# An instruction order written by numbers: other places for 29 kinds of work in a transformer layer's attention

## The chip, the cores and the metric

The kernel runs on one core of one Trainium2 chip. The metric is the device time of one execution, in microseconds (us). A core has five engines that each work through a queue of their own in order: TensorE (PE in the profile), VectorE (DVE), ScalarE (ACT), GpSimd (POOL) and SyncE (SP), whose queue here only sends transfers. They wait for each other by semaphores.

## The reference

One layer: attention in a latent space, a layer norm, a mixture of experts (2 of 8), a second layer norm. x has the shape 8 x 1024 x 256, all in float32. The change touches the attention alone:

```python
qkv = x @ c_attn_w.T + c_attn_b
q, k, v = (heads(t) for t in jnp.split(qkv, 3, axis=2))      # 16 heads of 16
q_lat = rope(q @ q2l_w.T + q2l_b)                            # 32 latents per head
k_lat = rope(k @ kv2l_w.T + kv2l_b)
v_lat = v @ kv2l_w.T + kv2l_b
q_for_k = q_lat @ wqk_w.T + wqk_b
att = softmax(causal(einsum('bhql,bhkl->bhqk', q_for_k, k_lat) * L ** -0.5))
y = heads_back(einsum('bhqk,bhkl->bhql', att, v_lat) @ l2o_w.T + l2o_b)
x = layernorm(x + y @ cproj_w.T + cproj_b)
```

## The kernel before, in words

`attention_phase` works on 32 units: unit n is four heads (group g = n % 4) of one batch (b = n // 4). The softmax is taken in two passes. A first pass (S) multiplies q by k for every row to get each row's maximum; the maxima are then put as two more rows (high and low part) beside q, so that the second pass's product comes out with the maximum taken off and ScalarE can take the exp at once.

The work of a unit, by the names in the code (item, engine, line):

- X: load x of a batch (SP L313), cast it and take the rest on VectorE (L553, L555). V: the values of a batch on PE (L416), moved by ScalarE.
- LAT: load the weights lat_w (SP). Uq, Uk: two halves each of q and k, on PE (L427), moved by ScalarE (L496).
- SWAPq, SWAPk: SP sends u with its halves of the rows exchanged to u_rot (L317, L318), for the rope.
- ROPEq, ROPEk: six operations of GpSimd each, in the order cos, sin of the first half, cos of the second, add of the first, sin, add of the second (L634, L637, L642).
- WQ, QL: the product with wqk (PE L433), its high part (ScalarE L502) and low part (VectorE L562). KH, KL: high part of k (ScalarE L507) and low part (VectorE L569), a half each.
- STACKq, STACKk: SP copies the high and low parts to q_stack and k_stack (L328), two parts each, three transfers of 256 KB a part.
- S: 48 products of PE (L445), each followed by a maximum of VectorE (L577, L582). MT, MD: the maxima turned round by PE (L449), parted, and sent by SP to the stacks (L333).
- B: six steps s of four heads h, each two score products on PE (L387), two exps of ScalarE (L488) and in steps 0, 1, 4 and 5 a causal select of GpSimd (L650). PV: products with v (L404). OE: the sums moved to o_sb (ScalarE L522).
- PACK: SP sends the softmax sums and y_T (L340, L343). RCP: the reciprocal (VectorE L594). INV: SP sends it to the chip's memory, waits for the landing and sends it back spread out to inv_rep (L347, L352). Y, for every second unit: y_T times inv_rep on GpSimd (L656); it waits for inv_rep.
- Once per batch: RES and ZB (load x, add the bias on GpSimd L659), C (projection on PE L456, sum and statistics on VectorE), NORM (GpSimd), NX, ZT, G (norm and gate), STORE (SP L361, L363: x1, 1 MB, and the gate's values).

All engines take one common list of items, sorted by a number, their place. An engine does those of the items that concern it, in the list's order. A unit lasts 24 places, B of unit n has the places 24n + 4s + h, and everything else gets its place from the table `PLACES`: (first place relative to 24n, step between its parts).

```python
def put(name, *items):
    first, pace = PLACES[name]
    at.extend((first + pace * i, it) for i, it in enumerate(items))
...
first, width = PLACES["S"]
at += [(first + width * s_share[i], ("S", n) + it) for i, it in enumerate(row_parts)]
...
return [(24 * n + place, it) for place, it in at]
...
items = [it for _, it in sorted((p for n in range(UNITS) for p in unit_items(n)), key=lambda p: p[0])]
```

So while B of unit n runs, S of unit n + 1 and U, rope and stacks of unit n + 2 run too. The table fixes no time; the waits stand in the code, and an engine whose next item isn't ready stands still with all that is behind it. PE's products for S, U, WQ, MT, C, ZT, G and V share a ring of four PSUM banks in list order: each waits until the one four before it is emptied. The scores of B have three banks of their own: a score product waits for the exp three before it. STACKq and STACKk wait for the low parts and for the B that still reads their buffer.

Of the kernel before, what the change touches and what calls it, by code (L numbers as in the profile page):

```python
# [15 lines left out]
B, T, C = 8, 1024, 256  # L16
# [22 lines left out]
def weight_phase(nc, dram, wts, consts, lat_dram):  # L39
# [104 lines left out]

PLACES = {
    "LAT": (-51.75, 0), "Uq": (-50.25, 0.875), "SWAPq": (-49.25, 0), "ROPEq": (-44.25, 0), "WQ": (-41.5, 1.625),
    "QL": (-41, 1.125), "STACKq": (-34.75, 0.875), "Uk": (-43.5, 1), "SWAPk": (-43, 0), "ROPEk": (-36, 0.5),  # L150
# [4 lines left out]


def attention_phase(nc, dram, wts, consts, lat_dram, inv_dram, x1_dram, logits_dram):
# [1204 lines left out]
```

## Time and profile before

| | |
|---|---|
| time, median of 3 runs | 2861.65 us (2858.67 to 2868.06) |
| the profiled execution: time | 2861.65 us |
| its span, first to last instruction | 2859.9 us |
| TensorE's granted clock, mean | 0.837 of 2.4 GHz |
| attention, from about | 60 to 1830 us |
| one batch (four units) of attention | about 215 us |
| busy over the span: PE, DVE, ACT, POOL | 72%, 61%, 46%, 46% |

In the timelines of this profile a row gives start, duration, engine, line, operation, output and input, how many instructions are merged, and in brackets the idle time of the engine before it with what ended that. A row of the waits gives who waited for whom, the sum, the number of times and the longest.

### The profile page before, as it was taken

To read this page: it belongs to the slowest core of one execution; us is meant where nothing else is said; L and a number is where in the kernel's file an instruction comes from. 1 tells how busy PE (TensorE), PEld (TensorE's weight loads), DVE (VectorE), ACT (ScalarE), POOL (GpSimd) and SP (SyncE) were. 2 spreads that over 40 slices of the span, in tenths; PEclk is the share of its full clock that TensorE was granted. 3 is DMA by queue.
4 is the path that set the end of the run, shared out by engine and by line. 5 is a ranking of instruction groups with operands and counts; after the bars stand their busy time and mean duration, and the time that the engine had idled before them with its cause. 6 is when DMAs were issued, how large, how long until landed. Compare 5 with 4: busy or idle time off the path is not lost. (4 is left out here: it accounts for less than half of the span.)

```text
span 2859.9 us, 40717 instructions
## 1 busy us (share of the span) xinstructions
PE 2070.0 (72%) x11695; PEld 1411.8 (49%) x11696; DVE 1752.2 (61%) x4841; ACT 1329.2 (46%) x3188; POOL 1324.5 (46%) x1487
## 2 busy tenths in 40 slices
PE   2588888888888888889889889400099999996000
PEld 2444554554554554555555554200088888885000
DVE  2466575576576576576576574241067777775998
ACT  0154544554555555555555556111067777775112
POOL 1354444354354354454454352157644444443885
PEclk7698998998998998998997998655599999998555
DMA  3767667667567567567667663243022222222453
GB/s 112 107 119 127 100 104 140 97 104 143 96 105 143 96 104 145 98 104 143 98 104 143 97 103 75 47 57 46 4 64 68 68 68 68 68 68 89 145 169 110
DMA packets 189312, 282.09 MB, mean 99 GB/s; under 512 B 52236, under 2 KB 110356, under 8 KB 189100
## 3 DMA queue, kind: packets, MB, share of 16 engines
q1 hardware_dynamic: 172332, 244.79, 45.7%
q0 software_dynamic: 16768, 34.69, 4.3%
q8 instruction: 106, 1.74, 0.3%
q14 instruction: 106, 0.87, 0.1%
HBM read 97.53 MB, written 37.62 MB: 47 GB/s over the span
## 5 line engine op out<-in xcount | busy, mean ns | idle before, releaser
L488 ACT ACTIVATE probs<-scores_T 128x512 f32<-128x512 f32 (+3 forms) x1536 | 660.0, 492 | 426.6 <-PE scores_T L387 424.2
L650 POOL TENSOR_SCALAR_AFFINE_SELECT probs<-probs 128x256 f32<-128x256 f32 x512 | 205.2, 409 | 855.7 <-ACT probs L488 854.9
L445 PE MATMUL ring<-k_stack,q_stack_b 96*128 96x512 f32 (+3 forms) x1024 | 408.0, 445 | 43.5 <-DVE neg_part L577 34.9
L577 DVE TENSOR_REDUCE neg_part<-ring 128x1 f32<-128x512 f32 x512 | 330.9, 680 | 104.5 <-PE ring L445 102.1
L582 DVE CUSTOM_DVE_ANT_0 ring<-ring,mask 128x384 f32<-128x384 f32 (+3 forms) x512 | 240.5, 515 | 243.5 <-PE ring L445 241.4
L387 PE MATMUL scores_T<-q_stack_b,k_stack 98*128 98x512 f32 (+3 forms) x1024 | 336.3, 408 | 34.0 <-ACT probs L488 33.3
L404 PE MATMUL o_ps<-probs,v_ones 128*17 128x512 f32 (+3 forms) x3072 | 357.0, 539 | 0.1
L445 PEld LDWEIGHTS ring<-k_stack,q_stack_b 96*128 96x128 f32 x1024 | 198.4, 205 | 264.5 <-DVE neg_part L577 94.6
L582 DVE CUSTOM_DVE_ANT_0 ring<-ring,mask,neg_part 128x384 f32<-128x384 f32 (+3 forms) x512 | 259.9, 554 | 68.7 <-PE ring L445 67.8
L993 ACT ACTIVATE g<-ht_ps,ln_b,ln_g 128x128 f32<-128x128 f32 x544 | 217.6, 450 | 135.6 <-PE ht_ps L943 135.6
L387 PEld LDWEIGHTS scores_T<-q_stack_b,k_stack 98*128 98x128 f32 x1024 | 200.7, 212 | 92.6 <-ACT probs L488 67.0
L445 PE MATMUL ring<-k_stack,q_stack_a 96*128 96x384 f32 (+3 forms) x512 | 151.9, 362 | 98.7 <-DMA k_stack<-u_rot 97.5
L427 PE MATMUL ring<-x_hi,lat_w 128*128 128x512 f32 x512 | 193.2, 420 | 35.6 <-DVE x_lo L555 29.6
L921 POOL TENSOR_TENSOR h_rstd<-h_ve,minus_half 128x1 f32<-128x1 f32 x136 | 75.7, 556 | 283.8 <-DVE h_ve L1037 283.8
L496 ACT ACTIVATE u<-ring,lat_bias 128x512 f32<-128x512 f32 x128 | 88.4, 690 | 249.6 <-PE ring L427 180.5
L634 POOL TENSOR_TENSOR u<-u,cos 128x512 f32<-128x512 f32 x128 | 165.0, 1289 | 57.0 <-DMA u_rot<-u 56.5
L1020 DVE TENSOR_TENSOR g_lo<-g,g_hi 128x256 fp32r<-128x256 f32 x272 | 115.9, 426 | 101.7 <-ACT g_hi L997 101.5
L777 POOL DMA_INDIRECT token_of_slot<-ids,slot x128 | 137.7, 1076 | 83.3 <-issue 43.3
L914 POOL DMA_INDIRECT x_in<-x,token x136 | 159.2, 1170 | 35.6 <-issue 24.9
L445 PEld LDWEIGHTS ring<-k_stack,q_stack_a 96*128 96x128 f32 x512 | 92.6, 207 | 163.7 <-issue 120.6
L642 POOL TENSOR_TENSOR u<-u,u_rot 128x512 f32<-128x512 f32 x128 | 163.9, 1280 | 9.2
L955 PE MATMUL y_ps<-w_hi,g_hi 128*128 x544 | 165.3, 304 | 0.5 <-issue 0.4
(176 smaller groups left out, 4497.9 us busy)
## 6 DMA issues: line engine op xcount, KB each, us to landing
u_rot<-u SPq DMA_DIRECT2D x128, 256.0 KB, 3.7
k_stack<-u_rot SPq DMA_DIRECT2D x128, 256.0 KB, 6.6
y_rows<-y_out SPq DMA_DIRECT2D x136, 128.0 KB, 2.1
lat_w<-lat_split SPq DMA_DIRECT2D x32, 512.0 KB, 8.1
q_stack_a<-u_rot SPq DMA_DIRECT2D x64, 256.0 KB, 7.6
q_stack_b<-u_rot SPq DMA_DIRECT2D x64, 256.0 KB, 10.3
k_stack<-u SPq DMA_DIRECT2D x64, 256.0 KB, 6.2
x_raw<-in_xT SPq DMA_DIRECT2D x16, 512.0 KB, 5.1
```

Source lines behind the costliest of these rows:

```text
L387: nc.tensor.matmul(sc[(t + j) % 3][:, HALF - w:HALF], k_stack[:, n % 2, h, P * kb:P * kb + P], q_stack[c][:, row_buf(n, c), h, q0 - HALF * ...
L404: last = nc.tensor.matmul(o_ps[32 * h:32 * h + VW, q0 - HALF * c:HALF], v_ones[:, b % 2, kb, HG * g + h, :], probs[:, s % 2, h, cols], sta ...
L427: last = nc.tensor.matmul(out[:], lat_w[:, kc, side, w_, :], a[:, kc, cols], start=i == 0, stop=i == 5)
L445: nc.tensor.matmul(out[:, 0:k1 - k0], q_stack[qb // 4][0:3 * L, row_buf(n, qb // 4), h, P * (qb % 4):P * (qb % 4) + P], k_stack[0:3 * L, n ...
L488: nc.scalar.activation(probs[:, s % 2, h, cols], sc[(t + j) % 3][:, HALF - w:HALF], ACT.Exp).then_inc(exp_done, 1)
L577: nc.vector.tensor_reduce(neg_part[:, n % 2, col], src[:], AX_X, ALU.max, negate=True).then_inc(max_taken, 1)
L582: nc.vector.tensor_tensor_reduce(out=src[:, 0:w], in0=src[:, 0:w], in1=consts["mask"][:, HALF - w:HALF], scale=-1.0, scalar=neg_part[:, n ...
L634: nc.gpsimd.tensor_tensor(u[s][:, cols], u[s][:, cols], consts["cos"][:, cols], ALU.mult).then_inc(cos_done[s], 1)
L642: nc.gpsimd.tensor_tensor(u[s][:, cols], u[s][:, cols], u_rot[s][:, cols], ALU.add).then_inc(rope_done[s], 1)
L650: nc.gpsimd.affine_select(both, both, [[0, 2], [1, P]], ALU.is_ge, zero, base=0, channel_multiplier=-1).then_inc(kept, 1)
L955: nc.tensor.matmul(y_ps[j % 2][:, 0:C], a[j % 2][:, f, :], experts[w][:, bass.ds(e, 1), C * f:C * f + C], start=f == 0 and a is g_hi and w ...
L993: nc.scalar.activation(g[k % 2][:, f, :], ht_ps[k % 2][:, P * f:P * f + P], ACT.Gelu, bias=experts["ln1_b"][:, f, bass.ds(e, 1)], scale=ex ...
```

## The change

It is the table of places alone: 29 of its 32 entries get other numbers (PV, RCP and G keep theirs).

```diff
 PLACES = {
-    "LAT": (-51.75, 0), "Uq": (-50.25, 0.875), "SWAPq": (-49.25, 0), "ROPEq": (-44.25, 0), "WQ": (-41.5, 1.625),
-    "QL": (-41, 1.125), "STACKq": (-34.75, 0.875), "Uk": (-43.5, 1), "SWAPk": (-43, 0), "ROPEk": (-36, 0.5),
-    "KH": (-34.25, 1.75), "KL": (-33.75, 1.125), "STACKk": (-29.75, 6.375), "S": (-27.75, 22.375), "MT": (-4.5, 0),
-    "MD": (-3, 0), "PV": (5, 2), "OE": (11.5, 15.625), "PACK": (27, 0), "RCP": (29.75, 0), "INV": (29.5, 0),
-    "Y": (38, 0), "X": (-60.75, 2), "V": (-24.75, 1.125), "RES": (1.5, 0), "ZB": (9.5, 0), "C": (37.75, 1),
-    "NORM": (45.75, 0), "NX": (52.25, 0.75), "ZT": (53.5, 1.125), "G": (55, 1.125), "STORE": (68.5, 0)}
+    "LAT": (-51, 0), "Uq": (-50.5, 0.875), "SWAPq": (-47.5, 0), "ROPEq": (-45, 0), "WQ": (-41.5, 1.75),
+    "QL": (-41.25, 1.625), "STACKq": (-35, 1.125), "Uk": (-42.75, 0.875), "SWAPk": (-42.25, 0), "ROPEk": (-36, 0.75),
+    "KH": (-34, 1.5), "KL": (-33, 1.375), "STACKk": (-29.25, 7), "S": (-28, 22.375), "MT": (-6, 0), "MD": (-0.5, 0),
+    "PV": (5, 2), "OE": (11.5, 15.875), "PACK": (26.25, 0), "RCP": (29.75, 0), "INV": (31.5, 0), "Y": (36.25, 0),
+    "X": (-60, 1.75), "V": (-22.5, 0.875), "RES": (2, 0), "ZB": (11.5, 0), "C": (37.25, 1), "NORM": (48.25, 0),
+    "NX": (52, 0.625), "ZT": (53, 1.125), "G": (55, 1.125), "STORE": (66.25, 0)}
```

A number matters only where it changes the order within one engine's queue. Sorted out by hand, in the steady state, with B(s,h) for the B of the unit that runs:

| queue | before | after |
|---|---|---|
| SP | STACKk first part, LAT, STORE | STORE, STACKk first part, LAT; all else in the same order |
| POOL | ROPEk: cos sin cos add, Y, sin add | ROPEk: cos, Y, sin cos add sin add |
| POOL | NORM between B(5,1) and B(5,2) | NORM after the next unit's B(0,0) |
| ACT, PE | Uk 1 before B(1,1), Uk 2 before B(1,2) | Uk 1 after B(1,1), Uk 2 after B(1,2), two S products more ahead of it |
| ACT | KH 1 before B(3,2) | KH 1 after B(3,2); KH 2 after B(3,3) in both |
| ACT, PE | MT after B(4,3) | MT before B(4,3) |
| ACT, PE | V between the last unit's B(5,3) and B(0,3) | V between B(0,1) and B(1,1) |
| PE | C, ZT and S | C one S product earlier; a few ZT one or two items earlier; all S a quarter of a place earlier against B |
| DVE | KL 1, KL 2, X | KL 1 two, KL 2 two to three, X two S maxima later; NX up to one item earlier |

## Rows read from the trace of the kernel before

**Rows 1.** The page: TensorE's busy tenths in 40 slices, and the maxima's group.

```profile
PE   2588888888888888889889889400099999996000
...
L582 DVE CUSTOM_DVE_ANT_0 ring<-ring,mask,neg_part 128x384 f32<-128x384 f32 (+3 forms) x512 | 259.9, 554 | 68.7 <-PE ring L445 67.8
```

**Rows 2.** Busy time per engine, granted clock and transfers in one batch's stretch.

```profile
915.00:1130.00 215.00, 186.23 (x1020) 113.83 (x1012) 135.30 (x391) 109.74 (x250) 96.80 (x118) 0.90 0.66 115
```

**Rows 3.** The waits from 200 to 1800 us: who, total us, times, longest.

```profile
PE ring L445 <- DMA k_stack<-u_rot: 73.0, 14, 10.5
...
ACT u_rot L507 <- POOL u L642: 45.1, 14, 5.2
...
PE ring L456 <- POOL y_T L656: 40.8, 7, 6.3
...
DVE x_hi L553 <- DMA x_raw<-in_xT: 23.1, 7, 6.7
```

**Rows 4.** Timelines of ScalarE and TensorE, 903 to 922 us (place A).

```profile
913.10 0.63 ACT L507 ACTIVATE u_rot<-u 128x512 fp32r<-128x512 f32 x1 [2.03 <-POOL u L642]
...
919.47 0.63 ACT L507 ACTIVATE u_rot<-u 128x512 fp32r<-128x512 f32 x1 [3.79 <-POOL u L642]
920.00 1.85 ACT L488 ACTIVATE probs<-scores_T 128x512 f32<-128x512 f32 x4
...
920.64 0.69 PE L387 MATMUL scores_T<-q_stack_b,k_stack 98*128 98x384 f32 x1 [3.23 <-ACT probs L488]
```

**Rows 5.** Timeline of GpSimd, 903 to 922 us (place A).

```profile
909.32 1.27 POOL L637 TENSOR_TENSOR u_rot<-u_rot,sin 128x512 f32<-128x512 f32 x1
...
914.42 2.38 POOL L656 TENSOR_TENSOR y_T<-y_T,inv_rep 128x1024 f32<-128x1024 f32 x1 [1.36 <-DMA inv_rep<-inv_sums]
916.76 1.27 POOL L637 TENSOR_TENSOR u_rot<-u_rot,sin 128x512 f32<-128x512 f32 x1
```

**Rows 6.** Timeline of TensorE at place B, 945 to 984 us.

```profile
951.33 0.40 PE L445 MATMUL ring<-k_stack,q_stack_b 96*128 96x512 f32 x1
...
951.74 0.45 PE L445 MATMUL ring<-k_stack,q_stack_b 96*128 96x512 f32 x1
...
982.42 1.09 PE L445 MATMUL ring<-k_stack,q_stack_a 96*128 96x128 f32 x4 [9.32 <-DMA k_stack<-u_rot]
```

**Rows 7.** Timelines of SP, GpSimd and ScalarE at place C, 998 to 1025 us.

```profile
1003.03 0.51 SPq L317 DMA_DIRECT2D u_rot<-u  x1
...
1018.64 2.34 POOL L656 TENSOR_TENSOR y_T<-y_T,inv_rep 128x1024 f32<-128x1024 f32 x1 [6.28 <-DMA inv_rep<-inv_sums]
...
1023.64 1.09 ACT L488 ACTIVATE probs<-scores_T 128x512 f32<-128x512 f32 x2 [8.80 <-PE scores_T L387]
```

**Rows 8.** Place D, 1060 to 1096 us: timelines, and the store's us to landing.

```profile
1073.69 0.69 DVE L553 CAST x_hi<-x_raw 128x1024 fp32r<-128x1024 f32 x1 [2.99 <-DMA x_raw<-in_xT]
...
1077.35 0.63 SPq L328 DMA_DIRECT2D q_stack_b<-u  x1
...
1087.16 0.55 SPq L328 DMA_DIRECT2D k_stack<-u_rot  x1
...
1095.65 0.50 PE L445 MATMUL ring<-k_stack,q_stack_a 96*128 96x128 f32 x3
...
x<-z SPq DMA_DIRECT2D x1, 1024.0 KB, 9.5
```

**Rows 9.** SP at B; transfers (KB, us to landing) at B, then at C.

```profile
952.24 0.51 SPq L317 DMA_DIRECT2D u_rot<-u  x1
...
957.61 0.64 SPq L328 DMA_DIRECT2D q_stack_a<-u_rot  x1
...
q_stack_b<-u SPq DMA_DIRECT2D x1, 256.0 KB, 18.2
...
k_stack<-u SPq DMA_DIRECT2D x1, 256.0 KB, 11.0
...
k_stack<-u_rot SPq DMA_DIRECT2D x2, 256.0 KB, 5.4
```

## The prediction

> **What bounds the kernel now.** I began with the page's forty slices and its costliest groups [rows 1]. The change touches only the attention stage, slices 2 to 25, where TensorE is 8 to 9 tenths busy. Then I cut that stage into stretches of one batch, which is four units [rows 2]: of 215 us PE is busy 186 us. So PE sets the pace, with 28 to 29 us of holes per batch. The list of waits [rows 3] names what ends the holes, and the timelines, read for PE's gaps above 1.2 us, show that they come back at four places of each batch:
>
> - **Place A**, unit 2 of a batch (the sample is batch 3, 903 to 922 us). PE waits 3.2 us for an exp [rows 4]. The exp is late because ScalarE stands in its queue at KH (L507), 2.0 us and then 3.8 us, for GpSimd's rope [rows 4]. GpSimd in turn had Y (L656) between the ropes, which waited 1.4 us for inv_rep [rows 5]. This comes in 7 batches; ScalarE's 14 waits sum to 45.1 us [rows 3].
> - **Place B**, unit 3. PE stands 9.3 us before the first S product of the next unit, for the k_stack transfers [rows 6]. Seven of the 14 such waits, 73.0 us together with a longest of 10.5 [rows 3], are here; 7 x 9.3 = 65 us leave the other seven about 1.1 us each, and those follow place A.
> - **Place C**, unit 0 of the next batch. C needs Y, and Y waits 6.3 us for inv_rep [rows 7]; PE waits for that 40.8 us in 7 batches [rows 3].
> - **Place D**, unit 1. VectorE stands 3.0 us before the cast of x (L553) [rows 8], the ring isn't emptied, and PE stops with it. VectorE's seven waits of this kind are 23.1 us [rows 3].
>
> A to D with the 1.1 us are 3.2 + 9.3 + 6 + 3 + 1.1 = 22 to 23 us of a batch's 28. No instruction is added or removed, so only these waits, and new ones, can change.
>
> **The change, part by part.**
>
> *Y three ropes earlier on GpSimd, place A.* Y still waits for a transfer that lands at 914.4 us [rows 5]; what leads to it (the sums, the reciprocal, the order on SP) stands as before. GpSimd would be free for Y at 909.3 us, after its first rope operation, and now idles 5.1 us. Y ends at 916.8 us, and the five ropes left follow, 1.27 us each [rows 5]. The first half's add ends at 916.8 + 3 x 1.27 = 920.6 us, where KH began at 913.1; the second's at 923.1, where KH began at 919.5 [rows 4]. Between the two KH only one exp pair is left (the other now goes ahead of both), so the lateness of the first KH costs nothing that the second doesn't cost too. The exps behind the second start at 923.7 instead of 920.0 us, and PE's score product of 920.6 us goes to 924.2: 3.6 us. There is a credit: k_stack's transfers are sent late (about 922 us), but find the DMA engines drained. At C, where they are sent that way, they land in 5.4 us, against 11.0 us at B [rows 9]. So they are there before PE wants them, and the 1.1 us that PE waited behind A goes. I take 3.6 - 1.1 + 0.5 (a longer stretch at 1.2 GHz; the batch's mean clock is 0.90 of 2.4 GHz [rows 2]) = +3.0 us, 7 times: **+21 us**. Bounds: 1.5 (a later wait takes up half) and 4.5 (no credit, and twice the clock's share).
>
> *Uk later, so SWAPk later.* On PE the second Uk product now stands behind two S products and one pair of B that used to follow it. These took from 951.33 to 952.19 us [rows 6]: +0.9 us. SWAPk waits for it, and behind SWAPk in SP's queue stand INV, inv_rep and STACKq: at B SWAPk goes at 952.24 us and STACKq at 957.61 us [rows 9], with nothing between but these and the round trip of inv. From there the DMA engines are full until k_stack has landed, so the end moves as the start does, +0.9 us; KL on VectorE is also behind two more maxima of 0.55 us [rows 1], so k_stack is sent about a us later. I take **+1.2 us at B** (0 to 1.6), 7 times: +8.4 us. At C the same queue starts inv_rep 0.9 us later (SWAPk at 1003.03 us [rows 7]), Y and C with it, and one S product that PE did before this wait it now does after it (0.4 us): **+1.3 us at C** (0.5 to 2), 7 times: +9.1 us. At A INV is held back by the reciprocal, not by SWAPk, so nothing is added. The ropes behind Y cost little at C: ScalarE stood there 8.8 us for PE's scores until 1023.6 us and then has 1.1 us of exps [rows 7], and the first half's add would end at 1018.6 + 0.9 + 2.3 + 3.8 = 1025.6 us. The first three units, which wait for k_stack by the same chain, give +2 us together.
>
> *X two maxima later on VectorE, place D.* Two maxima, 1.1 us [rows 1], are done ahead of the cast, which ends no earlier, as it waits for a transfer [rows 8]. PE gets two more free ring places. **-0.6 us** (0 to -3.0), 7 times: -4 us.
>
> *The store of x1 (1 MB) ahead of k_stack, place D.* It will be sent when SP is through with STACKq, at 1078 us, not behind k_stack. Beside k_stack and lat_w it lands in 9.5 us, so it would be through at 1087.5; k_stack is sent from 1087.2 to 1089 us, lands in some 5.5 us, about 1094, and PE wants it at 1095.65 [rows 8]. So I take nothing; the bound is +3 us per batch, if part of the store still runs. The Trainium skill (DMA: Bandwidth & Descriptors, "Queues, rings and completion order") says that each DMA engine takes its descriptors in ring order but that completion isn't first in, first out for the queue. The trace agrees with the second half: at B q_stack_b's last transfer took 18.2 us, and k_stack's middle one, sent some us later, took 11.0 [rows 9]. By ring order a store not yet read stands ahead of k_stack, and the sum would get the 3 us.
>
> *The rest* (V up to 2.25 places later, MT one B earlier, ZT, NX and C a little earlier, NORM a few selects later, all S a quarter of a place earlier): the same work in stretches where PE is full. Taken as nothing; the bound on either side is a third of the 6 us of small holes per batch, 2 x 7 = 14 us.
>
> **Sum:** 21 + 8.4 + 9.1 + 2 - 4 = **+36 us** on the profiled execution (span 2859.9, time 2861.65 us, which is also the median of the three runs): **2898 us**, 1.3% slower.
>
> **The rivals.**
>
> *1, the other side: VectorE no longer stands before the cast of x.* For it: the two maxima, and NX and ZT earlier, give it work for part of the 3.0 us. Against it: the cast's end is set by a landing. Price: at most all of D, 23.1 us [rows 3]. It decides if A, B and C together stay under 3.3 us a batch; at their low bounds (1.5, 0, 0.5) they cost 14 us, and the time is 2861.65 + 14 - 23.1 = **2853 us**.
>
> *2, the lateness at A is taken up.* If the waits behind A absorb it, C and half of B remain: 9.1 + 4 - 4 = +9 us, **2871 us**, and with gains in the small holes no change. Against it: B hangs on SWAPk, which comes later in the same delayed stream, so it can't make up what was lost a unit before.
>
> *3, the store collides with k_stack:* 7 x 3 = 21 us more, **2919 us**. For it: the 18.2 us of q_stack_b. Against it: some 9 us between the two sends.
>
> **How the numbers follow.** Forecast 0.6, rival 1 0.12, rival 2 0.13, rival 3 0.15. The range holds the forecast with its bounds (A alone moves it by 10 us either way), rival 3 and most of rival 2: 2860 to 2922 us; rival 1 stays out. A difference of 0.3% (8.6 us) is about what a measurement of this kernel tells from none. Faster by more: rival 1, 0.12. Within: the larger part of rival 2, 0.1. Slower: 0.78.
>
> **What would show it.** Right: GpSimd idles about 5 us before Y at A; ScalarE's waits at KH grow from 45.1 us by some 25; PE's gap at A grows to 6 or 7 us; the gaps at B are 10 us and more; PE's wait for y_T at C grows by an eighth or more. The whole is wrong if inv_rep lands some 4 us sooner in the new kernel (then Y costs nothing at A, and C shrinks), or if the small holes close.

## The result and the profile after

The changed kernel takes **2943.6 us** (median of 4 runs, 2942.3 to 2946.4) against 2864.6 us of the kernel before in the same comparison: ratio 1.028, 95% interval 1.0257 to 1.0301. It is 79 us slower, where 36 were forecast; the range ended at 2922 us. The profiled execution of the changed kernel took 2965.3 us, 22 us above its other runs, so its own sums are somewhat large. All lines from `PLACES` on have a number one lower than before (S is L444, MT L448, C L455, Y L655, KH L506, exp L487).

The page: TensorE's busy tenths, and its line of maxima that answers to [rows 1].

```profile
PE   2588878887887887888789788710069999997000
...
L581 DVE CUSTOM_DVE_ANT_0 ring<-ring,mask,neg_part 128x384 f32<-128x384 f32 (+3 forms) x512 | 257.5, 555 | 75.0 <-PE ring L444 73.9
```

Six batches, from the first place A to the seventh, in the columns of [rows 2]: the kernel before, then the changed one.

```profile
270.62:1562.80 1292.18, 1125.89 (x6072) 688.78 (x6073) 808.11 (x2329) 655.04 (x1489) 580.42 (x702) 0.89 0.66 114
...
277.14:1639.40 1362.26, 1130.10 (x6072) 690.24 (x6072) 805.64 (x2329) 661.63 (x1489) 580.49 (x703) 0.87 0.62 108
```

A batch now lasts 227.0 us instead of 215.4. PE is idle for 38.7 us of it, 11.0 more than before (27.7). For the same 6072 products it is busy 0.7 us more a batch, at a mean granted clock of 0.87 instead of 0.89.

The waits from 200 to 1900 us, which answer to [rows 3]. All four that were named before grew (k_stack's from 73.0 us, KH's from 45.1, y_T's from 40.8, x_raw's from 23.1). Those for neg_max (L448) and z (L462) are new: PE stands 1.2 us before each MT, and 1.5 us before a ZT product in each batch. The wait for neg_max at L444 is, but for the start of the stretch, place D.

```profile
PE ring L444 <- DMA k_stack<-u_rot: 77.4, 9, 11.6
ACT u_rot L506 <- POOL u L641: 70.5, 14, 10.1
...
PE ring L455 <- POOL y_T L655: 48.7, 7, 8.0
...
PE ring L444 <- DVE neg_max L581: 41.8, 8, 7.3
PE ring L448 <- DVE neg_max L581: 36.7, 30, 2.2
DVE x_hi L552 <- DMA x_raw<-in_xT: 34.2, 8, 6.9
...
PE ring L462 <- DVE z L609: 10.4, 7, 1.5
```

Place A of the same batch as in [rows 4, 5], on GpSimd, ScalarE and TensorE. GpSimd stands 6.3 us for inv_rep with one rope operation done and five to do, and ScalarE's KH and PE's score product stand behind it.

```profile
947.37 1.29 POOL L633 TENSOR_TENSOR u<-u,cos 128x512 f32<-128x512 f32 x1
954.97 2.34 POOL L655 TENSOR_TENSOR y_T<-y_T,inv_rep 128x1024 f32<-128x1024 f32 x1 [6.31 <-DMA inv_rep<-inv_sums]
957.26 1.26 POOL L636 TENSOR_TENSOR u_rot<-u_rot,sin 128x512 f32<-128x512 f32 x1
...
961.00 0.63 ACT L506 ACTIVATE u_rot<-u 128x512 fp32r<-128x512 f32 x1 [8.38 <-POOL u L641]
...
962.16 0.69 PE L386 MATMUL scores_T<-q_stack_b,k_stack 98*128 98x384 f32 x1 [7.71 <-ACT probs L487]
```

TensorE's other gaps above 1.2 us in this batch: places B and C, the new one before MT, the new one before ZT, and place D.

```profile
1025.66 1.48 PE L444 MATMUL ring<-k_stack,q_stack_a 96*128 96x128 f32 x5 [9.16 <-DMA k_stack<-u_rot]
...
1063.56 2.04 PE L455 MATMUL ring<-cproj_w,y_T 128*128 128x256 f32 x4 [6.12 <-POOL y_T L655]
...
1078.75 0.27 PE L448 MATMUL ring<-ident,neg_max 128*32 128x128 f32 x1 [2.19 <-DVE neg_max L581]
...
1098.02 0.41 PE L462 MATMUL ring<-ident,z 128*128 128x128 f32 x2 [1.49 <-DVE z L609]
...
1124.11 0.58 PE L444 MATMUL ring<-k_stack,q_stack_b 96*128 96x256 f32 x1 [5.52 <-DVE neg_max L581]
```

Over all batches the gaps at A sum to 56.7 us in seven (24.6 before), at B to 69.3 (65.5), at C to 48.7 (40.8) and at D to 32.8 in six (15.5). So D, which the prediction had shrink, doubled, and MT, which it had taken as nothing, is a fifth place.

### The profile page after: what moved, and what is told of

The parts are those of the page before. It is cut to its first block and busy times, and to the rows that moved or that the text cites. A ratio compares the mean times of both kernels' runs of the same rounds, so it can differ in the third digit from the quotient of the medians.

```text
span 2963.6 us, 40717 instructions
## 1 busy us (share of the span) xinstructions
PE 2089.5 (71%) x11695; PEld 1421.2 (48%) x11696; DVE 1754.0 (59%) x4841; ACT 1336.6 (45%) x3188; POOL 1327.8 (45%) x1487
## 5 line engine op out<-in xcount | busy, mean ns | idle before, releaser
L487 ACT ACTIVATE probs<-scores_T 128x512 f32<-128x512 f32 (+3 forms) x1536 | 661.5, 492 | 485.2 <-PE scores_T L386 480.8
L444 PE MATMUL ring<-k_stack,q_stack_b 96*128 96x512 f32 (+3 forms) x1024 | 396.2, 444 | 45.7 <-DVE neg_max L581 43.0
L403 PE MATMUL o_ps<-probs,v_ones 128*17 128x512 f32 (+3 forms) x3072 | 368.3, 555 | 0.1
L444 PEld LDWEIGHTS ring<-k_stack,q_stack_b 96*128 96x128 f32 x1024 | 194.8, 204 | 229.9 <-DVE neg_max L581 103.7
L444 PE MATMUL ring<-k_stack,q_stack_a 96*128 96x384 f32 (+3 forms) x512 | 157.3, 384 | 103.7 <-DMA k_stack<-u_rot 101.6
L426 PE MATMUL ring<-x_hi,lat_w 128*128 128x512 f32 x512 | 199.3, 432 | 29.6 <-DVE x_lo L554 29.6
L444 PEld LDWEIGHTS ring<-k_stack,q_stack_a 96*128 96x128 f32 x512 | 99.8, 218 | 175.5 <-issue 132.5
L1019 DVE TENSOR_TENSOR g_lo<-g,g_hi 128x256 fp32r<-128x256 f32 x272 | 115.9, 426 | 102.9 <-ACT g_hi L996 102.7
```

Source lines behind the costliest of these rows:

```text
L403: last = nc.tensor.matmul(o_ps[32 * h:32 * h + VW, q0 - HALF * c:HALF], v_ones[:, b % 2, kb, HG * g + h, :], probs[:, s % 2, h, cols], sta ...
L426: last = nc.tensor.matmul(out[:], lat_w[:, kc, side, w_, :], a[:, kc, cols], start=i == 0, stop=i == 5)
L444: nc.tensor.matmul(out[:, 0:k1 - k0], q_stack[qb // 4][0:3 * L, row_buf(n, qb // 4), h, P * (qb % 4):P * (qb % 4) + P], k_stack[0:3 * L, n ...
L487: nc.scalar.activation(probs[:, s % 2, h, cols], sc[(t + j) % 3][:, HALF - w:HALF], ACT.Exp).then_inc(exp_done, 1)
```

## The experiments

Each kernel is the one before with some entries of the table changed, or the changed one with some taken back. A ratio is that of its time to the kernel before in the same comparison; 0.1% is 2.9 us. The minus lines show the kernel that the experiment starts from.

**e1_mt.** MT alone, directly behind the last S product as in the change.

```diff
-    "MT": (-4.5, 0)
+    "MT": (-5.5, 0)
```

> The kernel before with MT alone moved, from behind B(4,3) to ahead of it and right behind the last S product (the order of the new kernel). Theory 1 (MT is a missed cost): in the new kernel PE's wait before MT is 40.4 us over 32 units, in the old one 2.0; at place B the k_stack wait takes it up, at the other 24 units it is paid, 24 x 1.2 = 29 us. So 2864 + 20 to 32 us. Rival (the wait at MT only moves idle time that PE would have had a few items later): within 5 us of the kernel before.

2886.6 us, **1.0086** (1.0056 to 1.0117). PE's wait before MT, 2.0 us in 1 before, is 39.0 us in 32. Some of it comes back at the next transfer: the waits for k_stack fall from 97.5 us to 85.0. The 20.5 us lie in the range of the first theory, not of the rival. The waits of e1_mt, whole span of the stage:

```profile
PE ring L449 <- DVE neg_max L582: 39.0, 32, 2.0
```

**e2_y.** Y and the step of ROPEk.

```diff
-    "ROPEk": (-36, 0.5)  "Y": (38, 0)
+    "ROPEk": (-36, 0.75)  "Y": (36.25, 0)
```

> The kernel before with Y alone moved ahead of three rope operations of GpSimd (Y and ROPEk get their new places). Theory of the prediction: +3.0 us at each of 7 places A, 2864 + 21 us. Rival 1 (the full growth of PE's gap at A in the new kernel, 4.6 us, is paid): 2864 + 32 us. Rival 2 (what stands behind A takes it up): under 2864 + 8 us.

2876.8 us, **1.0041** (1.0021 to 1.0061). The time lies between the prediction's theory and rival 2. PE's gap at A is 8.6 us instead of 3.2, more than in the forecast (61.8 us in seven batches for 24.6), yet a batch pays 1.7 us. The waits for k_stack are fewer (66.3 us in 8 for 73.0 in 14 between 200 and 1900 us): work that arrives later at its next wait waits less there. The gaps at D stay as they were (16.5 us in five batches, 15.5 in six before).

**e3_uk.** Uk, SWAPk and INV.

```diff
-    "Uk": (-43.5, 1)  "SWAPk": (-43, 0)  "INV": (29.5, 0)
+    "Uk": (-42.75, 0.875)  "SWAPk": (-42.25, 0)  "INV": (31.5, 0)
```

> The kernel before with the two Uk products, SWAPk and INV at their new places (on PE and ScalarE Uk stands behind one and two more B; SP's order stays). Theory of the prediction: SWAPk, inv_rep and the stacks start 0.9 us later, so +0.9 to 1.2 us at each of 7 places B and 7 places C, and 2 us in the first units: 2864 + 15 us. Rival (the start of SWAPk is held by ScalarE's wait for the old k_stack, which has time to pass now): 2864 + 0 to 4 us.

2887.2 us, **1.0071** (1.0045 to 1.0098). VectorE's wait for x_raw rises as well, from 23.1 us to 31.7, and the gap at D from 3.7 us to 5.0 (28.3 us in six batches for 15.5): on SP the load of x is sent directly behind inv_rep, which is behind SWAPk.

**e4_x_nx_zt.** X, NX and ZT.

```diff
-    "X": (-60.75, 2)  "NX": (52.25, 0.75)  "ZT": (53.5, 1.125)
+    "X": (-60, 1.75)  "NX": (52, 0.625)  "ZT": (53, 1.125)
```

> The kernel before with X two S maxima later on VectorE, and NX and ZT at their new places. Theory of the prediction: -0.6 us at each place D, 2864 - 4 us. Theory 2: the first ZT now comes before its NX is done (a new PE gap of 1.5 us in each batch of the new kernel), so +1.5 us x 7 = 2864 + 10 us, less up to 4 us. Theory 3 (the larger gap at D of the new kernel is made here, by X itself): 2864 + 17 us or more.

2846.1 us, **0.9944** (0.9916 to 0.9973): faster than both kernels, and by more than any of the three theories expected. PE's gaps don't show it: those at D sum to 17.8 us in six batches, for 15.5 before.

**e5_four.** These four groups in one kernel.

```diff
-    "MT": (-4.5, 0)  "Y": (38, 0)  "Uk": (-43.5, 1)  "X": (-60.75, 2)
+    "MT": (-5.5, 0)  "Y": (36.25, 0)  "Uk": (-42.75, 0.875)  "X": (-60, 1.75)
...
```

> The kernel before with the four groups of the first four runs together: MT; Y and ROPEk; Uk, SWAPk and INV; X, NX and ZT. Alone they gave +0.86, +0.41, +0.71 and -0.56%, 1.42% together, against 2.8% for the whole change. Theory 1 (the groups add up and the rest of the table costs the other 1.4%): 2864 + 41 us, ratio 1.014. Theory 2 (the groups act on each other: the gain of X, NX and ZT is there only while inv_rep and x are sent early, and is lost once Uk, MT and ZT delay them): ratio 1.022 or more, 2927 us and above.

2925.0 us, **1.0211** (1.0165 to 1.0257). The singles add up to 1.42%. Together the four cost 0.7% more, about what X, NX and ZT gain alone, as theory 2 says; but the interval of this run alone is 0.46% to either side, and the singles have theirs, so the 0.7% is no larger than its noise.

**e6_kl, e7_s, e8_v.** The other entries in three groups: KH, KL, STACKk, RES, QL, WQ and STACKq; S and C; V, LAT, Uq, SWAPq, ROPEq, PACK, ZB, STORE, NORM, OE, MD and RES. Of each the entries that change an order most:

```diff
-    "KH": (-34.25, 1.75)  "KL": (-33.75, 1.125)  |  "S": (-27.75, 22.375)  "C": (37.75, 1)  |  "V": (-24.75, 1.125)  "STORE": (68.5, 0)
+    "KH": (-34, 1.5)      "KL": (-33, 1.375)     |  "S": (-28, 22.375)     "C": (37.25, 1)  |  "V": (-22.5, 0.875)   "STORE": (66.25, 0)
...
```

> The kernel before with KH, KL, STACKk, QL, WQ and STACKq at their new places (KH behind one more B on ScalarE, KL behind two to three more maxima on VectorE; SP's order stays). Theory 1 (they are the missed rest: k_stack is sent later in each unit, and PE waits for it at B): +0.3 to 0.8%. Theory 2 (k_stack's landing is set by the full DMA engines, KL's place costs nothing): within 0.2% of the kernel before.

2877.7 us, **1.0027** (0.9999 to 1.0054). The gap at A, where KH and KL stand, grew from 24.6 us in seven to 38.8; those at B, where theory 1 looked for the cost, did not (63.6 us in seven for 65.5). The interval leaves both theories their range.

> The kernel before with S a quarter of a place earlier against all else, and C half a place earlier, so that one S product less stands ahead of most items on PE. Theory 1 (PE comes earlier to waits whose end is fixed, with one S product less done): +0.4 us at each of 7 places B, C and at A, +0.3%. Theory 2 (nothing): within 0.15%.

2880.7 us, **1.0048** (1.0028 to 1.0068). The 0.3% of theory 1 lies at the interval's low end. At D a product of S now waits for the ring place of the gate's logits, which VectorE empties late: 25.5 us in six, where the gaps at D were 15.5. The waits of the trace of e7_s:

```profile
PE ring L445 <- DVE logits L617: 25.5, 6, 4.6
```

> The kernel before with all that is left of the change at its new places: V, LAT, Uq, SWAPq, ROPEq, PACK, ZB, STORE, NORM, OE, MD, RES. In the queues this moves V behind two to four B, STORE ahead of k_stack on SP, NORM three selects later and one Uq product one S product earlier. Theory 1 (the store ahead of k_stack is the missed rest): PE waits for k_stack behind D, +3 us x 7, +0.7%. Theory 2 (nothing): within 0.15%.

2882.9 us, **1.0062** (1.0043 to 1.0081). PE's gaps above 1.2 us don't say why: from 200 us to the wait before the last C they sum to 164 us, as they do before (164 us; e7_s has 178, the changed kernel 251). The loss stands in PE's busy time (see below).

**e10_after_old_mt, e9_after_old_x.** The changed kernel with one group taken back, MT in the first, X, NX and ZT in the second.

```diff
-    "MT": (-6, 0)    |  "X": (-60, 1.75)  "NX": (52, 0.625)  "ZT": (53, 1.125)
+    "MT": (-4.5, 0)  |  "X": (-60.75, 2)  "NX": (52.25, 0.75)  "ZT": (53.5, 1.125)
```

> The changed kernel with one number back: MT (-4.5, 0), so the transposed maxima stand behind B(4,3) again, everything else as changed (2943.6 us). If the step MT costs what it cost alone, 20.5 us, the time falls to about 2923 us and TensorE's wait for neg_max before MT falls from 40.4 us in 32 to a few us. Rival (another wait takes its place, as the groups share the same holes): less than a third comes back, 2937 us or more, although the wait for neg_max goes.

2913.5 us, **1.0151** (1.0121 to 1.0182). By the two ratios (1.0280 and 1.0151) MT back gives 1.3%, some 37 us of the 79, at least as much as it cost alone. The wait for neg_max falls from 40.4 us in 32 to 2.6 in 1. Here the first theory was right: the rival expected 2937 us or more.

> The changed kernel with X, NX and ZT at their places of before, everything else as changed (2943.6 us). If the gain that the three groups gave alone (20.1 us) also stands in the changed kernel, taking them back costs it and the time rises to about 2963 us. Rival (X behind two more maxima has no room any more once SP sends the loads of x later, behind a later SWAPk: the cast then makes the gap of 5 to 6 us before the score product in unit 1): taking them back costs nothing or gains up to 10 us, 2933 to 2946 us, and VectorE's 34.2 us of waits for x_raw grow while the gaps in unit 1 stay.

2948.2 us, **1.0257** (1.0219 to 1.0294), against 1.0280 of the changed kernel: the intervals overlap, and taking X, NX and ZT back changes nothing that can be measured. Their gain, 0.56% alone, doesn't exist in the changed kernel. The rival was right in the time. Its detail was not: VectorE's wait for x_raw, 31.7 us, didn't grow, and PE's wait at D is now for the logits.

**e14_uk_x.** The Uk group of e3_uk and the X group of e4_x_nx_zt together.

```diff
-    "SWAPk": (-43, 0)     "X": (-60.75, 2)
+    "SWAPk": (-42.25, 0)  "X": (-60, 1.75)
...
```

> The kernel before with Uk, SWAPk and INV at their new places (2887.2 us alone, +21 us against the 2866.2 of its own runs of before) and X, NX, ZT at theirs (2846.1 us alone, -20 us). If the two add up, the time is that of before, within 0.3%. Rival (later SWAPk sends the loads of x later, too, and takes the gain of X away): the pair costs nearly what the Uk group costs alone, 1.0055 or more of before, and TensorE's gap before the score product in unit 1 is 5 us.

2894.9 us, **1.0091** (1.0062 to 1.012). Added up it would be 0.71 - 0.56 = 0.15%. Beside a later SWAPk the gain of X, NX and ZT is gone, as the rival said. VectorE's wait for x_raw, 23.1 us before [rows 3], is that of e3_uk (31.7 us), and not that of e4_x_nx_zt. The waits of e4_x_nx_zt, 200 to 1900 us:

```profile
DVE x_hi L553 <- DMA x_raw<-in_xT: 20.4, 9, 6.5
```

The waits of e14_uk_x, with Uk later as well. PE's gap at D is 5.9 us in it, where e4_x_nx_zt has 3.7. The wait for z is 1.7 us before a ZT product in each batch, which neither group has alone (e4_x_nx_zt's second theory had looked for it there):

```profile
DVE x_hi L553 <- DMA x_raw<-in_xT: 32.0, 8, 7.0
...
PE ring L463 <- DVE z L610: 16.4, 8, 4.4
```

**e16_x_alone.** X without NX and ZT.

```diff
-    "X": (-60.75, 2)
+    "X": (-60, 1.75)
```

> The kernel before with X (-60, 1.75) alone: the cast of x two maxima later on VectorE. If it is X that gave the 20 us of its group, the time is 0.993 to 0.996 of before. Rival (NX and ZT, done one S product earlier, gave them): within 0.2% of before. The prediction's term was -4 us, 0.9986.

2863.3 us, **0.9968** (0.9947 to 0.9989): 9 us faster by the ratio. So X gives some of the group's 16 us (0.56%); the two intervals overlap, and whether NX and ZT add anything isn't shown. The wait for x_raw falls to 15.8 us in 8. PE's gap at D is below 1.2 us in the sample, but in five of the other batches it is 1.7 to 3.6 us, now before a product of the gate; all five sum to 14.6 us, hardly less than the 15.5 before.

**e13_v_alone, e17_store_alone, e18_norm_alone.** Three entries of e8_v, each alone.

```diff
-    "V": (-24.75, 1.125)  |  "STORE": (68.5, 0)  |  "NORM": (45.75, 0)
+    "V": (-22.5, 0.875)   |  "STORE": (66.25, 0) |  "NORM": (48.25, 0)
```

> The kernel before with V (-22.5, 0.875) alone: the products of the values two places later, between B(0,1) and B(1,1) of unit 0. If V makes the loss of its group of twelve entries (17.7 us, of which the stretch behind unit 0's start had 9), the time is 1.003 to 1.006 of before. Rival (the store sent ahead of k_stack, or NORM behind the next unit's first selects, makes it): within 0.15% of before.

2867.2 us, **0.9988** (0.9969 to 1.0007): nothing.

> The kernel before with STORE (66.25, 0) alone: x1, 1 MB, is sent ahead of the first part of STACKk and of LAT instead of behind them. If the store is what makes the loss of the group of twelve entries (17.7 us; V alone cost nothing), the time is 1.003 to 1.007 of before and TensorE's waits for k_stack (97.5 us in 17) grow by 10 us or more. That is also the prediction's rival 3, +3 us per batch, 1.007. The prediction itself took it as nothing: within 0.2% of before. Rival (NORM or Uq): likewise within 0.2%.

2874.1 us, **1.0025** (1.0007 to 1.0043): some 7 us. TensorE's waits for k_stack, 101.1 us in 17 against 97.5 in 17, didn't grow by the 10 us expected. So a store sent ahead seems to cost something here, but not by a later k_stack. Place D of e17_store_alone shows why: SP's sends, then the store and k_stack with their us to landing.

```profile
1081.28 0.78 SPq L361 DMA_DIRECT2D x<-z  x1
...
1090.32 0.55 SPq L328 DMA_DIRECT2D k_stack<-u_rot  x1
...
x<-z SPq DMA_DIRECT2D x1, 1024.0 KB, 9.0
...
k_stack<-u_rot SPq DMA_DIRECT2D x2, 256.0 KB, 5.4
```

The store lands at about 1090.3 us, when k_stack is sent, and k_stack takes 5.4 us as in the kernel before.

> The kernel before with NORM (48.25, 0) alone: GpSimd takes the norm of a batch behind the first causal select of the next unit instead of between the last two of this one, and NX, ZT and G, which use its output, find it later. If this makes the loss of the group of twelve entries (17.7 us), the time is 1.003 to 1.007 of before. Otherwise within 0.2% of before.

2864.2 us, **0.9999** (0.9979 to 1.0019): nothing. The three singles give 0.12% of the 0.62% of their group. The rest stays open: it is in the nine other entries or in what these do in company.

**e11_x_inv.** X, NX and ZT new, and INV ahead of SWAPk on SP.

```diff
-    "INV": (29.5, 0)
+    "INV": (28.9, 0)
```

> The kernel before with X, NX and ZT at their new places (2846.1 us alone) and INV (28.9, 0), which sends the sums' reciprocals on SP ahead of SWAPk instead of behind it. If TensorE's wait for y_T at C (40.8 us in 7) ends with inv_rep's landing, an earlier INV takes some 1 to 2 us off each: 2830 to 2840 us. Rival: SP, which waits in INV for the landing of the first transfer, holds SWAPk up, the rope and KH come later at A and k_stack at B, and the time is 2850 us or more.

2910.1 us, **1.0132** (1.0103 to 1.0162). The rival was right, and the loss is far above the 2850 us where its range began. SP stands in INV until VectorE has the reciprocal and the first transfer has landed. SWAPk is sent behind that, and its data come behind inv_rep's. SP, then GpSimd and ScalarE of e11_x_inv at place A:

```profile
923.56 0.34 SPq L347 DMA_DIRECT2D inv_sums<-inv  x1
924.99 0.59 SPq L352 DMA_DIRECT2D inv_rep<-inv_sums  x1
925.62 0.52 SPq L317 DMA_DIRECT2D u_rot<-u  x1
...
938.72 1.26 POOL L634 TENSOR_TENSOR u<-u,cos 128x512 f32<-128x512 f32 x1 [8.32 <-DMA u_rot<-u]
...
943.67 0.63 ACT L507 ACTIVATE u_rot<-u 128x512 fp32r<-128x512 f32 x1 [10.28 <-POOL u L642]
```

**e12_x_ylate.** X, NX and ZT new, and Y behind all six ropes.

```diff
-    "Y": (38, 0)
+    "Y": (39, 0)
```

> The kernel before with X, NX and ZT at their new places (2846.1 us alone) and Y (39, 0), behind all six rope operations of GpSimd, the other way round than in the change, where Y ahead of three more of them cost 10.7 us. If the waits of ScalarE at KH (45.1 us in 14) come from Y among the ropes, they fall by 20 us or more, the gap at A closes (3.2 us, 7 times) and the time is about 2826 us. Rival: Y comes 1.3 to 2.5 us later at C, where TensorE waits for it, and takes as much there as A gives: 2846 us.

2865.5 us, **0.9986** (0.9973 to 1.0), slower than 0.9944 without it. ScalarE's waits at KH fell as expected, from 44.7 us in e4_x_nx_zt to 16.2, but the time didn't follow, and not because of C: TensorE's wait for y_T is 57.0 us for 52.7. The waits for k_stack took the place, 115.9 us for 78.8. At A the scores of B come in time now, and the S products behind them are held by the transfer instead: the first starts 29.5 us after SWAPk was sent, and 29.4 us after it in e4_x_nx_zt. The waits of e12_x_ylate, and its TensorE at A:

```profile
PE ring L445 <- DMA k_stack<-u_rot: 115.9, 20, 10.7
...
ACT u_rot L507 <- POOL u L642: 16.2, 14, 2.1
```

```profile
922.42 1.08 PE L445 MATMUL ring<-k_stack,q_stack_a 96*128 96x128 f32 x4 [5.95 <-DMA k_stack<-u_rot]
```

**e15_x_ukearly.** X, NX and ZT new, and Uk and SWAPk one B earlier, against the change.

```diff
-    "Uk": (-43.5, 1)  "SWAPk": (-43, 0)
+    "Uk": (-44.5, 1)  "SWAPk": (-43.75, 0)
```

> The kernel before with X, NX, ZT at their new places (2846.1 us alone) and Uk (-44.5, 1), SWAPk (-43.75, 0): one B earlier, where the change has it one later. If k_stack's wait at B and inv_rep's at C hang on SWAPk, both shrink by about a us, and the time is 2830 to 2838 us. Rival (something else on SP or the DMA engines sets the landing, so that only a later SWAPk counts): 2843 to 2850 us.

2841.9 us (2828.1 to 2865.9), **0.9911** (0.9883 to 0.9939). It beats both kernels, by 0.9% and 3.6%; against e4_x_nx_zt the intervals overlap. The time lies between the two expectations, the waits (of an execution of 2858.1 us) speak for the first: all four that hang on SWAPk fell (k_stack from 78.8, y_T from 52.7, KH from 44.7, x_raw from 20.4 in e4_x_nx_zt). The waits of e15_x_ukearly:

```profile
PE ring L445 <- DMA k_stack<-u_rot: 68.9, 13, 9.4
...
PE ring L456 <- POOL y_T L656: 43.8, 8, 13.7
ACT u_rot L507 <- POOL u L642: 31.1, 14, 4.4
...
DVE x_hi L553 <- DMA x_raw<-in_xT: 8.7, 7, 3.9
```

## Why the prediction was wrong

The last column is read from the profiled execution of each kernel, from 60 us to the start of the last C. It says how much longer than before PE stood idle, and how much longer it was busy.

| term of the sum | forecast, us | measured alone, us (ratio of 2865) | PE idle, busy, us |
|---|---|---|---|
| Y three ropes earlier | +21 | +12 (6 to 17) | +25.5, -14.1 |
| Uk and SWAPk later | +19.5 | +20 (13 to 28) | +28.6, -2.4 |
| X two maxima later | -4 | -9 (-15 to -3) | +11.4, -7.6 |
| the same with NX and ZT | | -16 (-24 to -8); 0 beside a later SWAPk | +1.6, -16.0 |
| the rest: MT | 0 | +25 (16 to 34); 37 when taken back | +29.4, -1.2 |
| the rest: S and C | 0 | +14 (8 to 19) | +14.8, +1.1 |
| the rest: KH, KL and others | 0 | +8 (0 to 15) | +11.5, +0.3 |
| the rest: V, the store and ten others | 0 | +18 (12 to 23), of which the store 7 | +1.1, +14.6 |
| sum | +36 | 79 for the whole change | +82.3, +18.5 for the whole change |

**The step that failed is "The rest ... Taken as nothing"**, with its bound of 14 us. Its four groups cost 64 us alone. The bound was a third of the small holes that PE had; but that limits only what a shift can win or spoil in holes that exist, and three of these four groups made new ones. MT is the plainest: it depends on the last of 48 maxima. Behind B(4,3) PE had work while VectorE finished; directly behind the last S product it stands 1.2 us, 32 times. "The same work in a stretch where PE is full" was true of the stretch and not of the item.

**Idle and busy.** The stage of the kernel before, the changed one, e4_x_nx_zt and e8_v, in the columns of [rows 2]:

```profile
60.00:1813.95 1753.95, 1491.79 (x8009) 903.66 (x8007) 1058.82 (x3060) 871.36 (x1975) 772.24 (x934) 0.88 0.64 111
...
60.00:1914.74 1854.74, 1510.25 (x8011) 912.45 (x8009) 1056.51 (x3060) 879.80 (x1976) 772.55 (x934) 0.86 0.60 105
...
60.00:1799.53 1739.53, 1475.79 (x8006) 892.86 (x8004) 1061.34 (x3060) 870.64 (x1975) 773.11 (x934) 0.89 0.64 112
...
60.00:1829.59 1769.59, 1506.37 (x8010) 910.99 (x8009) 1056.97 (x3060) 872.99 (x1976) 772.46 (x934) 0.88 0.63 110
```

The gain of X, NX and ZT and the loss of V's group are hardly in PE's idle time: PE does the same products in 16 us less and 15 us more. The mean granted clock goes the same way: 0.840 over the six executions of e4_x_nx_zt against 0.837 of the kernel before beside them, 0.833 over the ten of e8_v against 0.836. Single executions of one kernel scatter by as much, so only the means tell. The prediction gave the clock one term, 0.5 us a batch at A, 3.5 us in all; in the profiled execution of the changed kernel PE's busy time grew by 18.5 us. Why one order is granted more than another stays open. One execution a kernel is little for such a split, as executions of one kernel differ by 10 us and more.

**Y, place A.** The mechanism is as forecast: GpSimd idles 6.3 us before Y (forecast 5), and the gap at A is 8.1 us on average where 6 to 7 stood in the text. That the waits at KH come out as forecast (70.5 us for 45.1 + 25) is luck: with Y alone they are 138.0 us, and KH moves as well in the changed kernel. The net price was over-sized: 12 us, the lower bound of 1.5 us a batch. The gaps at A cost 37 us more in e2_y, PE's idle time 25.5: a third is taken up behind A, as rival 2 has it, k_stack's waits by 6.7 us of it. The other 14 us are in PE's busy time, in an execution that was the shortest of its seven.

**Uk and SWAPk.** Right in size, partly by luck. B and C grew (in e3_uk over the whole stage k_stack's waits from 97.5 us to 106.2, y_T's from 55.2 to 58.6), C by 3.4 us where 9.1 were forecast. The gaps at A grew by 7.5 us, where "nothing is added" stood, and those at D by 12.8 us, which was not in the sum: the loads of x hang on SWAPk as inv_rep does.

**X, place D.** Alone it wins more than the 4 us, but not by the gaps at D, which the forecast and rival 1 had closing: they are 14.6 us for 15.5 in e16_x_alone. In company it wins nothing, and in the changed kernel the gaps at D grow from 15.5 us to 32.8; e3_uk, where the load of x is sent later and X stays, has 28.3. The prediction priced X against the landing of before ("the cast ends no earlier, as it waits for a transfer") and, in the paragraph ahead of it, had SWAPk, which stands ahead of that transfer in SP's queue, go later. These two steps needed to be joined.

**The store.** Taken as nothing, with rival 3 at 21 us: 7 us alone. The working by which the prediction took nothing holds: in the sample the store has landed when k_stack is sent, in the seven batches at most 1.2 us of it are left, and k_stack's 5.4 us are those of before; its waits grew by 3.6 us in 17. The 7 us come from elsewhere, and from where isn't shown. The Trainium skill (DMA: Bandwidth & Descriptors, "Queues, rings and completion order") says that each DMA engine takes descriptors in ring order. No run here shows it at this place, as the store was through or nearly so.

**The sum.** The singles sum to 0.86 + 0.41 + 0.71 - 0.56 + 0.27 + 0.48 + 0.62 = 2.79%, and the whole is 2.80%. By the ratios it is a coincidence of two effects that they agree: the first four groups together cost 0.7% more than their sum, and the whole costs 0.7% less than these four (2.11%) and the other three (1.37%) added. Each 0.7% is about as large as its noise; only the pair of e14_uk_x (0.91% for 0.15%) stands clear. Which of the other three overlap with what wasn't tried.

**The signs named ahead.** Right: GpSimd's idle time, KH's waits (by luck), y_T's (40.8 to 48.7 us, a fifth). Nearly: B, 9.9 us on average where 10 and more was forecast. Wrong: the gap at A, which is larger, and D. What was named as the way to be wholly wrong, inv_rep landing sooner or small holes closing, didn't come: the holes opened.

## What to carry to other kernels

When an order is shifted as a whole, list for every moved item what it waits for and how long ago that was done; an item with little slack costs its shortfall each time, though its engine looks full (here 1.2 us, 32 times). Follow one late transfer through its whole queue, with every send that stands behind it, and price the edits that meet in one place together. A wait removed at one engine is worth only the distance to the next wait behind it: 28.5 us less at KH bought nothing, because k_stack still came 29 us after SWAPk was sent. And split each gain or loss into the idle and the busy time of the engine that sets the pace before giving it to a wait.

## What the runs showed of the hardware

One size was unexpected: a queue that waits inside an item is dear for what stands behind it. In e11_x_inv SWAPk was sent 0.6 us after inv_rep, and GpSimd began the rope that needs it 13.1 us after SWAPk was sent (925.62 to 938.72 us). The two transfers of SWAPk took 8.7 us on average there, the later one 12.5; their median over the kernel before is 3.7. By the two ratios the time is 1.9% (54 us) above that of e4_x_nx_zt.

The same products took TensorE 1476 us of the stage in e4_x_nx_zt, 1492 in the kernel before and 1506 in e8_v. Their executions have a mean granted clock of 0.840, 0.836 to 0.837, and 0.833.

The Trainium skill (Perfetto Trace Analysis, "Tensor Engine Instruction (MATMUL, LD_WEIGHTS)") says that ScalarE, VectorE and GpSimd take their instructions strictly in order. The traces agree: KH's 10.3 us behind one rope in e11_x_inv is such a stall.
